# A new lead and end for the first expert mixture, more idle matmuls in the second routing, and two products of the last blocks exchanged

### What does this kernel compute?

```
scores = sigmoid(X @ gate_w.T)             # 32 experts
idx = top_k(scores + bias, 4)              # 4 experts a token
w = scores[idx] / sum(scores[idx])         # 0 where the expert's 256 places are full
out = sum over the 4 of  w * (silu(X @ W1[e]) * (X @ W3[e])) @ W2[e]
out = out + (silu(X @ sw1.T) * (X @ sw3.T)) @ sw2.T
```

### What does the change do?

It has four parts.

- Lead of the first mixture: SP issues the first four experts' weights when xn is ready, without waiting for the last context projection. The two halves of `up(0)`, `up(1)` and `up(2)` are separate calls, placed between the last key transposes, the place counts and the gate transposes. Half a now goes to banks 2 and 3, half b to banks 0 and 1, and the keys' second parts from block 5 on go to bank 5. ScalarE does `silu(0)` between the keys of block 6 and block 7. The gates of experts 1 and 2 are spread over the partitions by a matmul each (`select`, float32, 512 columns) from `gT` in place of the way through memory, which stays for experts 3 to 32. The 22 idle matmuls go, and two others come.
- End of the first mixture: the down products of the last expert are ordered by part (four tiles with `hi`, four with `mid`, four with `lo`), with a wait for each part, and VectorE adds tile 0, tile 1 and tiles 2 and 3 as each is finished. Tiles 2 and 3 add up in bank 4 in place of bank 7.
- Second routing: 20 idle matmuls in place of 10 after the first half's logits.
- Last blocks: `down(9)` stands ahead of `up(10)`.

The diff, cut to its core:

```diff
+        def sum0(t):
+
+            return ps[:, (6, 7, 4, 4)[t], (t == 3) * D:(t == 3) * D + D]
...
+        def keys_bank(b, part):
+
+            return 5 if b >= 5 and part else 1
...
-            sp.wait_ge(kv["proj"], NB)
...
-                sp.dma_start(gb[n % 4], scratch_g[n - 1:n, :].partition_broadcast(P)).then_inc(gb_in[n % 4], 16)
+                if n > 2:
+                    sp.dma_start(gb[n % 4], scratch_g[n - 1:n, :].partition_broadcast(P)).then_inc(gb_in[n % 4], 16)
...
-            sp.wait_ge(m0["down"], E0T)
+            sp.wait_ge(m0["end"], 3)
...
-            keys_turned(6, 0)
-            keys_turned(6, 1)
-            keys_turned(7, 0)
-            keys_turned(7, 1)
+
+            def silu(n):
+                act.wait_ge(m0["up_a"], n + 1)
+                if n >= 2:
+                    act.wait_ge(m0["t"], n - 1)
+                act.activation(sa[n % 2], bank(2 + n % 2), ACT.Silu, scale=1.0 / XS).then_inc(m0["silu"], 1)
 
...
+            def hi(n):
                 act.wait_ge(m0["g"], n + 1)
                 if n >= 4:
                     act.wait_ge(m0["down"], n - 3)
                 act.activation(hp[n % 4][0], t2[n % 2], ACT.Copy).then_inc(m0["hi"], 1)
+
+            keys_turned(6, 0)
+            keys_turned(6, 1)
+            silu(0)
+            keys_turned(7, 0)
+            keys_turned(7, 1)
+            silu(1)
+            act.wait_ge(m0["gt_ps"], 1)
+            act.activation(gT[0:E0, :], ps[0:E0, 5, :], ACT.Copy).then_inc(m0["gt"], 1)
+            hi(0)
+            mid(0)
+            hi(1)
+            for n in range(2, E0T):
+                silu(n)
+                mid(n - 1)
+                hi(n)
             mid(E0T - 1)
...
-                ins = dve.scalar_tensor_tensor(out=dst, in0=bank(2 + n % 2), scalar=1.0 / XS, in1=sa[n % 2],
+                ins = dve.scalar_tensor_tensor(out=dst, in0=bank(n % 2), scalar=1.0 / XS, in1=sa[n % 2],
...
-                    dve.wait_ge(gb_in[n % 4], 16 * (n // 4 + (n % 4 != 0)))
-                    dve.tensor_tensor(t2[n % 2], gb[n % 4], tb, ALU.mult).then_inc(m0["g"], 1)
+                    if n <= 2:
+                        dve.wait_ge(m0["sel"], n)
+                    else:
+                        dve.wait_ge(gb_in[n % 4], 16 * (n // 4 + (n % 4 == 3)))
+                    dve.tensor_tensor(t2[n % 2], bank(3 + n) if n <= 2 else gb[n % 4], tb, ALU.mult).then_inc(m0["g"], 1)
...
-            dve.wait_ge(m0["down"], E0T)
-            y0 = ps[:, 6:8, :].rearrange("p b (t n) -> p (b t) n", n=D)
-            dve.tensor_tensor(x[:, 0, :], y0[:, 0, :], x[:, 0, :], ALU.add).then_inc(m0["x"], 1)
+            dve.wait_ge(m0["end"], 1)
+            dve.tensor_tensor(x[:, 0, :], sum0(0), x[:, 0, :], ALU.add).then_inc(m0["x"], 1)
             dve.wait_ge(m0["x"], 1)
             first = measure(x, 0, 1)
-            dve.tensor_tensor(x[:, 1:TT, :], y0[:, 1:TT, :], x[:, 1:TT, :], ALU.add).then_inc(m0["x"], TT - 1)
+            dve.wait_ge(m0["end"], 2)
+            dve.tensor_tensor(x[:, 1, :], sum0(1), x[:, 1, :], ALU.add).then_inc(m0["x"], 1)
+            dve.wait_ge(m0["end"], 3)
+            dve.tensor_tensor(x[:, 2:4, :], bank(4).rearrange("p (t n) -> p t n", t=2), x[:, 2:4, :], ALU.add).then_inc(m0["x"], 2)
...
-                if 2 * b + part:
-                    pe.wait_ge(kv["keys"], 2 * b + part)
+                before = 2 * b + part - (1 if b >= 6 or (b == 5 and part) else 0)
+                if before:
+                    pe.wait_ge(kv["keys"], before)
+                if (b, part) == (5, 1):
+                    pe.wait_ge(at["z"], 16)
...
-            keys_turn(5, 1)
-            kv_turn(7)
-            keys_turn(6, 0)
-            keys_turn(6, 1)
-            keys_turn(7, 0)
-            keys_turn(7, 1)
-            pe.wait_ge(kv["keys"], 2 * NB)
...
+            def up(n, halves_=(0, 1)):
...
-                for half, dst in ((0, n % 2), (1, 2 + n % 2)):
+                for part in halves_:
...
+                            ins = pe.matmul(bank(n % 2 if part else 2 + n % 2), wn[:, c * 256 + part * 128:c * 256 + part * 128 + 128], xp[k][:, c, :],
...
+            def select(n):
+                pe.matmul(bank(3 + n), bc(ident[0:E0, n - 1:n], [E0, P]), gT[0:E0, :], start=True, stop=True,
+                          skip_group_check=True).then_inc(m0["sel"], 1)
+
+            def down(n):
+                pe.wait_ge(m0["lo"], n + 1)
+                if n == 0:
+                    pe.wait_ge(m0["g"], 2)
+                for t in range(TT):
+                    for k in range(3):
+                        ins = pe.matmul(sum0(t), hp[n % 4][k][:, t * P:(t + 1) * P], w0[n % 4][:, 512:768],
+                                        start=(n == 0 and k == 0 and t < 3), stop=False, skip_group_check=True)
+                ins.then_inc(m0["down"], 1)
+
+            keys_turn(5, 1)
+            kv_turn(7)
+            up(0, (0,))
+            keys_turn(6, 0)
+            pe.wait_ge(kv["raw"], NB)
+            up(0, (1,))
+            keys_turn(6, 1)
+            up(1, (0,))
+            keep_clock(2, 6)
+            keys_turn(7, 0)
+            keys_turn(7, 1)
             pe.wait_ge(m0["mask"], 1)
...
+            pe.wait_ge(kv["keys"], 2 * NB - 1)
+            up(1, (1,))
+            pe.wait_ge(kv["keys"], 2 * NB)
             pe.wait_ge(m0["gate"], 1)
...
             ins.then_inc(m0["gt_ps"], 1)
+            up(2, (0,))
+            pe.wait_ge(m0["gt"], 1)
+            select(1)
+            select(2)
+            up(2, (1,))
+            down(0)
+            for n in range(3, E0T):
+                up(n)
+                down(n - 2)
+            down(E0T - 2)
+            for k, part in enumerate(("hi", "mid", "lo")):
+                pe.wait_ge(m0[part], E0T)
...
-            for n in range(E0T):
-                if n >= 2:
-                    up(n)
-                if n == 2:
-                    keep_clock(22, 6)
-                if n >= 2:
-                    down(n - 2)
-            down(E0T - 2)
-            down(E0T - 1)
+                    ins = pe.matmul(sum0(t), hp[(E0T - 1) % 4][k][:, t * P:(t + 1) * P], w0[(E0T - 1) % 4][:, 512:768],
+                                    start=False, stop=(k == 2), skip_group_check=True)
+                    if k == 2 and t != 2:
+                        ins.then_inc(m0["end"], 1)
...
-            pe.wait_ge(m0["x"], TT)
...
-            keep_clock(10, 7)
+            keep_clock(20, 7)
...
-                if j + 1 < NBLK:
+                if j + 1 < NBLK - 1:
                     up(j + 1)
                 if j + 2 < NBLK:
                     turn_block(j + 2)
+                if j == NBLK - 1:
+                    up(j)
                 down(j)
```

More of the change, by code:

```diff
@@ L575, in keys_turned @@
                 act.wait_ge(kv["keys_ps"], 2 * b + part + 1)
-                act.activation(kT[0:KQ2, b, lo_ * P:(lo_ + n) * P], ps[0:KQ2, 1, :].bitcast(BF16)[:, 0:n * P], ACT.Copy).then_inc(kv["keys"], 1)
+                act.activation(kT[0:KQ2, b, lo_ * P:(lo_ + n) * P], ps[0:KQ2, keys_bank(b, part), :].bitcast(BF16)[:, 0:n * P],
+                               ACT.Copy).then_inc(kv["keys"], 1)
             def norm_turned(n, h):
```

27 lines of the change are left out of this document (3 added, 24 removed).

### What does the profiler show before the change?

The page is one execution under the profiler, slowest core; times in us unless marked ns, Lnnn a source line. Parts: engine busy times, 40 slices in busy tenths (PEclk is TensorE's granted clock), DMA queues, the critical chain, the costliest instruction groups (busy, mean ns, idle before and its releaser), DMA issues.

```text
span 568.2 us, 15207 instructions
## 1 busy us (share of the span) xinstructions
PE 524.9 (92%) x6433; PEld 367.2 (65%) x6433; DVE 325.6 (57%) x671; ACT 300.4 (53%) x511; POOL 124.1 (22%) x217
## 2 busy tenths in 40 slices
PE   3899999769999999789999999999979979999994
PEld 2657667435666666435676767676556647999993
DVE  4454573434666666567998989898146684011101
ACT  0346556635656666257887878777714412333330
POOL 5104404613333344250000000000060043000004
PEclk9899999969999999999999999999989998999999
DMA  8916603503555554550000000000080001998812
GB/s 312 396 40 221 234 12 91 180 14 107 153 155 151 146 160 132 175 196 3 2 3 4 3 3 3 2 4 4 2 298 1 2 1 38 240 380 275 292 38 92
DMA packets 35362, 64.89 MB, mean 114 GB/s; under 512 B 3328, under 2 KB 24832, under 8 KB 34912
## 3 DMA queue, kind: packets, MB, share of 16 engines
q1 hardware_dynamic: 34768, 62.87, 33.7%
q0 software_dynamic: 384, 1.05, 0.6%
q10 hardware_dynamic: 144, 0.01, 0.0%
HBM read 59.92 MB, written 4.00 MB: 112 GB/s over the span
## 4 chain that ended last, share of the span: by engine, by line
PE 82%; DVE 7%; DMA 4%; POOL 3%; ACT 2%; issue 2%; SPq 0%; POOLq 0%; DVEq 0%; ACTq 0%
PE ps L1316 15%; PE ps L1593 10%; PE ps L1702 9%; PE ps L1670 8%; PE ps L1615 7%; PE ps L1716 7%; PE ps L1894 6%; PE ps L1417 4%; PE ps L1294 2%; PE ps L1430 2%; PE ps L1443 2%; PE ps L1397 2%; DVE region L1096 2%; DMA ctx64T<-in_ctx64T 1%; PE ps L1282 1%
## 5 line engine op out<-in xcount | busy, mean ns | idle before, releaser
L1096 DVE TENSOR_REDUCE region<-ps 128x1 f32<-128x512 f32 x192 | 124.1, 688 | 18.0 <-PE ps L1670 18.0
L789 ACT ACTIVATE region<-ps 128x1024 f32<-128x1024 f32 (+1 forms) x112 | 105.9, 963 | 19.7 <-PE ps L1702 19.2
L1670 PE MATMUL ps<-ctx_kT,region 96*32 96x512 bf16 x768 | 82.1, 383 | 2.6 <-DVE region L1096 1.8
L1702 PE MATMUL ps<-region,ctx_kT 98*32 98x512 bf16 x832 | 72.5, 381 | 0.6 <-ACT region L767 0.4
L1716 PE MATMUL ps<-region,ctx_v 128*32 128x128 f32 (+1 forms) x1664 | 70.2, 272 | 0.0
L1593 PE MATMUL ps<-region 128*128 128x512 f16 x264 | 65.1, 392 | 1.3 <-ACT ctx_kT L576 0.8
L1716 PEld LDWEIGHTS ps<-region,ctx_v 128*32 128x32 f32 (+1 forms) x1664 | 56.7, 109 | 9.5 <-issue 0.3
L839 ACT ACTIVATE region<-ps,ctx_v 128x128 f32<-128x128 f32 x88 | 25.2, 368 | 57.1 <-PE ps L1316 57.1
L494 POOL TENSOR_TENSOR region<-region 128x512 f32<-128x512 f32 x33 | 38.1, 1156 | 76.1 <-ACT region L732 74.7
L1615 PE MATMUL ps<-region 128*128 128x256 bf16 x396 | 48.7, 273 | 2.4 <-DVE region L1048 2.4
L1615 PEld LDWEIGHTS ps<-region 128*128 128x128 bf16 x396 | 38.5, 98 | 14.3 <-DVE region L1048 3.5
(11 more groups left out here) (224 smaller groups left out, 842.2 us busy)
## 6 DMA issues: line engine op xcount, KB each, us to landing
region<-in_w SPq DMA_DIRECT2D x15, 1024.0 KB, 8.7
region<-in_ctxT SPq DMA_DIRECT2D x8, 1601.0 KB, 7.7
region<-gates SPq DMA_DIRECT2D x32, 256.0 KB, 3.5
ctx_kT<-in_w SPq DMA_DIRECT2D x7, 1024.0 KB, 7.5
region<-in_moe SPq DMA_DIRECT2D x33, 192.0 KB, 2.4
attn_weights<-in_wall SPq DMA_DIRECT2D x1, 2152.0 KB, 22.8
slots_x<-zeros SPq DMA_DIRECT2D x1, 1408.0 KB, 10.5
ctx_v<-in_b2row SPq DMA_DIRECT2D x1, 1024.0 KB, 5.0
```

The costliest lines, as they stand in the source:

```text
L789: act.activation(probs[u % NP_][:, 0:512 * n_keys], ps[:, pr:pr + n_keys, :].rearrange("p b n -> p (b n)"), ACT.Exp).then_inc(mq["exp"], 1)
L1096: ins = dve.tensor_reduce(mp[g % 2][:, j // 3, j % 3:j % 3 + 1], bank(4 + n % 2), AX.X, ALU.max)
L1670: ins = pe.matmul(ps[32 * i:32 * i + 32, at, :], QT[0:KQ, b, h + i // 2, 32 * (i % 2):32 * (i % 2) + 32], kT[0:KQ, b, 512 * c:512 * c + 51 ...
L1702: ins = pe.matmul(ps[32 * c:32 * c + 32, 2 * (u % 2) + i, :], kT[0:KQ2, b, k * P + 32 * c:k * P + 32 * c + 32], QT[0:KQ2, b, 8 * r:8 * r + ...
```

### What were the times without the change?

| | before |
|---|---|
| median of 3 runs | 569.2 us (567.25 to 570.67) |
| profiled execution, on the device | 570.37 us |
| its span, first to last instruction | 568.2 us |
| mean granted TensorE clock (1 = 2.4 GHz) | 0.977 |
| TensorE busy | 524.9 us, 92% of the span |
| VectorE, ScalarE, GpSimd busy | 57%, 53%, 22% |
| first mixture, first up-projection to last down product | 119.9 to 233.2 us |
| last blocks' down products to the end | 555.0 to 568.2 us |

### What was expected?

The prediction took TensorE's chain (82% of the span) as the bound, with time won where it waits, runs at 1.2 GHz or works uselessly. 11.4 + 1.0 + 1.5 + 3.5 = 17.4 off 569.2 gave 551.7 us, range 549.5 to 555.5.

### What happened to the run time?

New time over old: 0.9721, so faster.

| | before | changed |
|---|---|---|
| median, run side by side | 569.41 us (567.25 to 570.67, 4 runs) | 553.24 us (552.02 to 554.30, 4 runs) |
| ratio | | 0.9721, 95% interval 0.9688 to 0.9753 |
| median, in a second comparison | 570.22 us (11 runs) | 552.55 us (549.41 to 553.43, 6 runs); 0.9684, 0.9659 to 0.9709 |
| span of the profiled execution | 568.2 us | 550.6 us |
| mean granted TensorE clock in it | 0.977 | 0.996 |

The forecast was 551.7 us in a range of 549.5 to 555.5; the median fell by 16.2 us where 17.4 were forecast, and the profiled span by 17.6.

A forecast was written before the change was run, and what follows sets the result against it.

The forecast's parts named there:

- Lead: Before the first mixture's expert loop: `down(0)` starts at 123.45 us against 134.88, saving 11.4 us.
- the bound of twice the price: Selects before `down(0)`: at double the assumed 0.86 us each, they would cost 1.4 us.
- Rival A: The clock falls in the new lead too, `down(0)` starts near 126.5 us; time 554.8 us, chance 0.12.
- drain of 1.38 us: ScalarE's moved table load: a drain makes later work 1.4 us later, saving about 10.3 not 11.4; chance 0.03.
- End of the mixture: First mixture's last down products ordered by part: VectorE's sums start 1.2 us earlier, saving 1.0 us after split-sum cost.
- rival B: The clock still falls in the second routing, between logits and dispatch; the gain of 1.5 is 0; 553.3 us, chance 0.12.
- ten more fit in the gap: Second routing: ten more idle matmuls (2.16 us) end near 467.1 us, before xn at 467.41, and cost nothing.
- the term of 1.5: Second routing: transposes and logits at full clock, bounds 1.3 to 2.0 us, taken as 1.5 us saved.
- the dips of slices 2 and 30: Clock falls in two 14.2 us slices of the profile before, taken to lie where nothing is changed.
- Last blocks: `down(9)` exchanged with `up(10)`: store, return gathers and last sums come 3.5 us earlier, saving 3.5 us.
- Rival C: Last blocks: the block-10 branch ends last if over 0.4 us slower; some 2 of 3.5 stay; 553.2 us, chance 0.07.
- Rival D: The clock falls before the expert loop and stays down in it; near 640 us, chance 0.02.

The follow-up runs named there:

- no_early_up: The changed kernel with the up-projections of experts 0 and 1 put back behind the last context keys; 558.91 us, ratio 0.9822 to the kernel before.
- one_keys_bank: The changed kernel with all key transposes in PSUM bank 1 again, as before; 555.49 us, ratio 0.9775 to the kernel before.
- changed_again: The changed kernel run and profiled once more with no edit; 552.55 us, ratio 0.9684 to the kernel before.
- ten_idle: The changed kernel with 10 idle matmuls in place of 20 in the second routing; 553.54 us, ratio 0.9728 to the kernel before.
- up10_first: The changed kernel with `up(10)` ahead of `down(9)` again; 555.65 us, ratio 0.9778 to the kernel before.
- gates_by_memory: The changed kernel with gates 1 and 2 read back from memory, no selects, and 20 idle matmuls meanwhile; 555.44 us, ratio 0.9750 to the kernel before.
- filled: The changed kernel with more idle matmuls in the second routing's gaps (3 for 2, 5 for 2); 551.24 us, ratio 0.9680 to the kernel before.

### Why was the prediction right, and where it was not?

**Lead: right, in size and cause.** 11.4 were forecast, 11.3 came. By the runs: early up-projections 5.7 (3.65 order, 2.0 clock), selects 3.0, and 2.6 for the rest. For that rest two distances of `no_early_up` stand beside those of before: its sixteen up matmuls take 5.23 in place of 6.53, 1.3, as the clock comes back earlier; and from keys 7.0 to `up(0)` it is 2.80 in place of 3.83 (116.11 to 119.94), 1.0, with the second keys bank. The last 0.3 is not traced. The select was estimated at 0.86 from float32 down products and took 0.95 to 1.0; the bound of twice the price was far off. The 0.2 us that two of them cost more just fills the slack up to the end of `lo(0)` (123.89, half b of `up(2)` about 124.0), so it moved `down(0)` by 0.1 at most. Rival A did not happen in the changed kernel's lead: the clock was 1.00 in all windows from 112 to 126 us. `one_keys_bank` shows how near it may have been: there the clock was gone 0.8 us after a wait of 1.60. Two of the prediction's sums are off by 0.1: 119.65 and 3.0 give 122.65 and not 122.75, and 569.2 less 17.4 is 551.8 and not 551.7.

The prediction weighed a drain of 1.38 us behind a table load (the Trainium skill, ScalarE: Activation LUTs, section What ACT_TABLE_LOAD costs). In the changed kernel the activation ahead of the load ends at 115.23, the load starts at 115.25 and takes 1.28, and `silu(0)` starts at 116.54, 0.01 us later. The trace disagrees with the drain again, now with no gap on either side of the load.

**End of the mixture: right.** 1.0 forecast, 1.2 in the runs; the split sum cost 0.1 and not the 0.15 to 0.2 assumed. The loop in front of it took the same in both profiles, 94.20 and 94.16 us from `down(0)` to `down(31)`.

**Routing: rival B happened in the profile that was compared, and not in most of the others.** The step that ten more fit in the gap and hold the clock there was right for the gap alone: the idle matmuls ended 0.29 us before the transposes, and transposes and logits ran at full clock. What failed there is the term of 1.5, which needed the clock to hold as far as the dispatch. It fell 4 us later, at 457 to 458, and the eight idle matmuls at half rate held up the dispatch by 1.2 us: 0.2 was left. Where the clock holds, in six of the eight profiles of this kind, `changed_again` among them, the routing takes 6.37 to 6.38, which is 1.4 less than before, inside the bounds of 1.3 to 2.0. So the term was right in size where the clock held; the prediction gave rival B a chance of 0.12, and it came in two of eight. With ten idle matmuls the clock fell in both profiles, and the routing took 7.79 and 6.67. In the median `ten_idle` is as fast as the changed kernel: the twenty buy nothing that can be measured here.

**The stretch ahead of it: missed, and luck of one execution.** The prediction took the clock falls outside the change as fixed ("the dips of slices 2 and 30 lie where nothing is changed"). Slice 30 is such a fall in the kernel before, at the norm ahead of self-attention. Windows of before, then of the changed kernel at the same work, 12 us earlier:

```profile
418.00:420.00 2.00, 0.76 (x6) 0.52 (x5) 1.59 (x2) 0.60 (x1) 1.45 (x2) 0.85 1.09 400
420.00:422.00 2.00, 2.00 (x8) 1.73 (x7) 0.00 (x0) 0.60 (x1) 2.00 (x2) 0.50 1.02 389
```

```profile
405.00:407.00 2.00, 0.63 (x4) 0.42 (x4) 1.71 (x4) 0.60 (x1) 1.85 (x2) 1.00 1.10 387
407.00:409.00 2.00, 1.62 (x10) 1.50 (x11) 0.32 (x1) 0.60 (x1) 1.60 (x2) 1.00 1.01 397
```

The work is the same and the clocks are not. That gave 1.53 us that the prediction had nowhere. It is not a gain of the change: five kernels with the change's code there took 49.41 to 49.77, as before, and seven others had lost the clock just ahead of the stretch. The profiled 17.6 is thus the forecast's 17.4 with an error of 1.3 short and one of 1.5 over, and that they cancel is luck. The median, over executions with their falls at different places, fell by 16.2, and by 17.7 in the second comparison.

**Last blocks: right.** 3.5 forecast, 3.6 measured. Rival C, that the block-10 branch takes over, had a margin of 0.4 by the working. TensorE's product for the first tile ends near 545.66 (an estimate: a quarter of the 2.00 us from 545.16), and the first sum starts at 546.05 behind GpSimd, so about 0.4 was there. The second sum, which the trace has waiting for TensorE, started 0.68 us behind the first, as the others did: nothing was lost. A gain of more than this margin on the gathers' side alone would find TensorE in its way (argued, not run).

**Rival D** (the clock stays down in the loop) did not happen: behind the lead an up-projection takes 1.89 us and a down product 1.47 in the same timeline (each with the 0.16 by which rows overlap), and the first four down products start at 123.94, 126.99, 130.03 and 133.06, 3.03 to 3.05 us apart.

A page's rule stood beside rival A: micro-idles between groups of matmuls make the clock swing (the Trainium skill, TensorE: Matmul & The Clock Gate, section A second HAM failure mode: psum-queue depth-cycling). The trace agrees in the first profile's routing, where the clock fell with a wait of 0.62 us among small matmuls, and in `one_keys_bank`. It disagrees in `up10_first` and `gates_by_memory`, where the same wait of 0.62 did not move the clock, in `changed_again`, where one of 0.84 did not, and in the changed kernel's lead, with waits of 0.69, 0.45 and 0.26 in a row.

**Is there a better version?** `filled` has the lowest median, 551.24, but its ratio (0.9657 to 0.9704) overlaps that of `changed_again` (0.9659 to 0.9709). It would be better by the 1.2 us of the routing in those executions in which the fill alone keeps the clock; that there are any was not shown.

### What carries over to other kernels?

When a serial chain of small steps stands ahead of a dense loop, split the loop's first work into halves and put it between the steps: it took 3.65 us off the path and kept the clock for another 2.0 here. In a sum by parts, order the last accumulation by the part that comes last, so that only its share stands behind the last operand. Don't book a gain from "the clock holds" from one profile: profile the kernel several times, and look where its falls lie in each. An idle matmul put in to hold the clock delays what stands behind it twice as long if the clock has fallen ahead of it (3.51 us in place of 1.89 for eight).

### What did the runs show of the hardware?

The same program lost TensorE's clock at different places in two executions: at 457 us alone, or at 16, 238 and 402 us and not at 457. By the 14 profiles a fall cost 1.4 to 1.6 us near 238, 0.5 to 0.9 ahead of the self-attention's norm, 1.3 to 1.7 behind its transposes, and 1.2 in the routing with eight idle matmuls behind it. Six executions of the changed kernel in one comparison lay from 549.41 us at a mean granted clock of 0.997 to 553.43 us at 0.987.

A wait does not settle it: with 0.62 us among matmuls of 8 columns the clock fell in two profiles and held in others. Nor do idle matmuls: in the routing it held in all three kernels with the fill, but also in six of eight without; around the self-attention's norm it fell in both kernels with the fill. Which execution loses it where is open.
